# Three of six table chunks from high and low f32r halves in place of fp32 matmuls

## The chip, the cores and the metric

The kernel runs on the 8 cores of one Trainium2 chip. Each core has one batch element and does the whole program for it. The metric is the device time in microseconds of the slowest core. On each core TensorE (PE) multiplies, ScalarE (ACT) and VectorE (DVE) move and transform, GpSimd (POOL) adds and gathers, and SyncE (SP) and ScalarE issue the DMAs.

## The reference

Cross attention over a window of 9 keys for each query, and a feed-forward layer with binarized weights, each added to its input. What the change touches is the first line: the compressed keys `kv_c`, from which each key row gets its rotary part and its value part.

```python
kv_c = kv @ W_kvc                      # (750, 1024) @ (1024, 256) for each batch element
q_c = layernorm(x) @ W_dq              # (224, 1024) @ (1024, 384)
k_rope = rope(kv_c @ W_kr)
scores = (q_nope . (kv_c @ W_uk) + rope(q_c @ W_qr) . k_rope) * scale   # 16 heads
attn = softmax(where(seg - 8 <= key <= seg, scores, -1e30))
x = x + (attn @ (kv_c @ W_uv)) @ W_o
x = x + layernorm(x) @ (sign(W) * mean|W|).T + bias
```

Everything is float32.

## The kernel before

The program is written by hand: one instruction stream for each engine, in program order, held together by semaphores. An engine that waits for a semaphore does nothing of what stands behind.

It begins with a key table. The 750 context rows are cut into 6 chunks of 125 (`CK`). A chunk of the context (`CTX[:, c, :]`, 128 x 1000) is the stationary side of 8 matmuls (`KD`), the 256 columns of `W_kvc` (`KVW`) the moving side; L1023 is that matmul, in plain fp32, and its product is 125 x 256 in PSUM. In the loop from L1014 TensorE also turns the rows of the chunk before (`turn_rows`, L1001, after the third of the eight) and multiplies them by `W_kr` (`rope_rows`, L1011, after the seventh). After chunk 3 TensorE multiplies the column sums of x by ones for the layer norm's mean (L1032) and spreads the segment numbers over partitions (L1035). After chunk 5 it goes on to the W_dq matmuls (L1052), which first wait until five chunks' rows have been rotated (`row_rt`), then at each pair of blocks until the mean is subtracted. The eight heads' pairs, the attention and the projections follow.

ScalarE runs the loop from L467. For each chunk it copies the product out of PSUM (`ROW`, L470, counted in `row_full`), copies the turned rows (`ROW_T`, L474) and issues the store of the chunk before to the table in HBM (`store_rows`). Ahead of the loop stands one copy, the identity (L465), which waits for its DMA.

VectorE runs the loop from L760. At chunk c it rotates the rows of chunk c - 1 (`row_rotate`, L755, two instructions). Other work is laid between by hand: at c = 2 `segments()` (L687 to L690) and the sums over x (`x_sums()`, L740, L742, L744), at c = 3 the first half of the window mask (L712 to L717) and the five subtractions of the mean (L650), at c = 4 the second half of the mask (L719 to L724) and the key index (L697 to L704). After the loop come the sums of squares (L660, L662, L664) and the rotation of chunk 5's rows. GpSimd finishes the rotation (L378) and adds up the rows (L371).

SP's queue issues the loads in one order: W_kvc in four pieces, ctx chunks 1, 2 and 3, x, the small constants, ctx chunks 4 and 5 (all ctx chunks L296), then the weights, 8 slots in a ring, each load after the eighth waiting until TensorE has used its slot (L307). ctx chunk 0 is issued by ScalarE in four pieces.

Later stages already split their operands: for a product of f32r operands a high half (the value as f32r) and a low half (the rest) are made, and the helper `three` (L964 to L967) issues high by high, high by low and low by high.

```python
def three(out_, whi, wlo, xhi, xlo, first, final):
    pe.matmul(out_, whi, xhi, start=first, stop=False)
    pe.matmul(out_, whi, xlo, start=False, stop=False)
    return pe.matmul(out_, wlo, xhi, start=False, stop=final)
```

Of the kernel before, what the change touches and what calls it, by code (L numbers as in the profile page):

```python
# [39 lines left out]
CK = 125  # L40
# [59 lines left out]
DVE_GROUPS = (0, 1, 3)  # L100
HALF_M = KD // 2
FIRST = 4

C_ID = 0
C_ONE = C_ID + 128
# [38 lines left out]
def program(nc, x, ctx, seg, segg, kvc, kr, dq, uq, uk, qr, uv, wo, ff, ffn, bias, cst, pre, out):  # L144
# [5 lines left out]
    with es:  # L150
        def sb(name, shape, dt=f32):
            return es.enter_context(nc.sbuf_tensor(name, shape, dt))
# [6 lines left out]
        def sem(name):  # L159
# [7 lines left out]
        R1 = under("split", [128, SPLIT_N], f32r)  # L167
        R1F = sb("split_f32", [128, SPLIT_N])
        KVW_F = R1F[:, 0:KVW_N]
        KVW = R1F[:, 0:KVW_N].rearrange("p (k n) -> p k n", k=KD)  # L170
        CTX = R1F[:, KVW_N:KVW_N + CTX_N].rearrange("p (c n) -> p c n", c=NC)
        QL = R1[:, 0:2 * KV * H * N].rearrange("p (s d g h q) -> p s d g h q", s=2, d=KV, g=NGRP, h=H)
# [55 lines left out]
        WRAW = sb("w_raw", [128, NW, UW])  # L228
        WHI = sb("w_high", [128, NW, UW], f32r)
        C = sb("consts", [128, CW])  # L230
        PERM = sb("perm", [128, 128], f32r)
        IDENT_R = sb("ident_r", [128, 128], f32r)
        MV = sb("mask", [128, NGRP * KG], bf16)
# [23 lines left out]
        ff_dma = [sem(f"ff_dma{i}") for i in range(FF_LOADS)]  # L257
        names = (
            "clear qr_clear qr_lo_pool pt_clear idx_seg idx_mm idx_chain idx_ready mask_ready perm_ready "
            "tab_mm row_full row_t_mm row_t rope_mm row_rt row_rope mean_sum mean_mm mean_full mean_clear "  # L260
            "w_hi_act w_hi_dve w_hi_pool w_lo_pool w_lo_dve w_sign w_used "
            "x_sum x_chain ln_mean_mm ln_sub ln_sq ln_sqpart ln_sqsum ln_var_mm ln_std ln_ve ln_inv ln_n1 ln_n2 ln_rstd y_hi y_lo y_lo_pool "
            "qc_f nope_hi nope_lo rp_hi rp_lo swap_mm rope_t1 rope_t2 rope_sum qr_hi qr_lo abs_mm ql_hi ql_lo "
# [161 lines left out]
        def _(act):  # L425
# [38 lines left out]
            act.wait_ge(ident_dma, 16)  # L464
            act.activation(IDENT_R[:, :], IDENT, ACT.Copy).then_inc(S["perm_ready"], 1)  # L465

            for c in range(NC):  # L467
                e = c % 2
                act.wait_ge(S["tab_mm"], c + 1)
                act.activation(ROW[0:CK, c, :], PS[0:CK, 6 + e, 0:KVC], ACT.Copy).then_inc(S["row_full"], 1)  # L470
                act.wait_ge(S["row_t_mm"], c + 1)
                if c:
                    act.wait_ge(S["rope_mm"], c)
                act.activation(ROW_T, PS[:, 0, 0:KV * CK].rearrange("p (k n) -> p k n", k=KV), ACT.Copy).then_inc(S["row_t"], 1)  # L474
                if c:
                    store_rows(c - 1)
                if c == 2:
                    act.wait_ge(pre_dma, 48)
                    act.activation(PERM[:, :], PRE[:, P_PERM:P_PERM + 128], ACT.Copy).then_inc(S["perm_ready"], 1)
                if c == NC - 2:  # L480
                    norm_square(0)
# [139 lines left out]
        def _(dve):  # L621
# [124 lines left out]
            def row_rotate(c):  # L746

                e = c % 2
                dve.wait_ge(S["rope_mm"], c + 1)
                if c >= 2:  # L750
                    dve.wait_ge(S["row_rope"], c - 1)
                dve.wait_ge(table_dma, 16)
                for w in range(2):
                    cs = C[0:CK, C_KCS + R * c + HALF * w:C_KCS + R * c + HALF * (w + 1)]
                    ins = dve.tensor_tensor(RT[0:CK, e, w, :].rearrange("p (a n) -> p a n", a=2),  # L755
                                            PS[0:CK, rope_bank(c), 0:R].rearrange("p (a n) -> p a n", a=2),
                                            cs[:, None, :].to_broadcast([CK, 2, HALF]), ALU.mult)
                ins.then_inc(S["row_rt"], 1)

            for c in range(NC):  # L760
                e = c % 2
                if c:
                    row_rotate(c - 1)
                if c == 2:
                    segments()
                    x_sums()
                if c == 3:
                    window_mask(0)
                    for i in range(NG):
                        norm_center(0, i, 2)  # L770
                if c == 4:
                    window_mask(1)
                    key_index()
# [189 lines left out]
        def _(pe):  # L963
# [50 lines left out]
            for c in range(NC):  # L1014
                e = c % 2
                if c:
                    pe.wait_ge(ctx_dma[c], 16)
                if c >= 2:
                    pe.wait_ge(S["row_full"], c - 1)
                for k in range(KD):  # L1020
                    if c == 0 and k % (KD // FIRST) == 0:
                        pe.wait_ge(first_dma[k // (KD // FIRST)], 32)
                    last = pe.matmul(PS[0:CK, 6 + e, 0:KVC], CTX[:, c, CK * k:CK * (k + 1)], KVW[:, k, :], start=(k == 0), stop=(k == KD - 1))  # L1023
                    if c and k == 2:
                        turn_rows(c - 1)
                    if c and k == 6:
                        rope_rows(c - 1)
                last.then_inc(S["tab_mm"], 1)
                if c == 3:

                    pe.wait_ge(S["x_sum"], 1)
                    pe.matmul(psn(2), ONES, XSUM[:, 0, :], start=True, stop=True).then_inc(S["ln_mean_mm"], 1)  # L1032
                    pe.wait_ge(pre_dma, 48)
                    pe.wait_ge(S["idx_seg"], 1)
                    pe.matmul(PS[:, 5, 0:NT], PRE[0:TQ, P_E:P_E + 128], SEG_F[0:TQ, 0, 0:NT], start=True, stop=True).then_inc(S["idx_mm"], 1)  # L1035
# [315 lines left out]
```

## Time and profile before

| | us |
|---|---|
| median of 3 runs | 216.66 |
| lowest, highest | 216.19, 217.53 |
| the profiled execution | 217.63 |
| span of its slowest core (core 6) | 215.8 |
| spans of the eight cores | 211.7 to 215.8 |
| TensorE busy, share of the span | 196.4, 91% |
| VectorE busy | 130.3, 60% |
| ScalarE busy | 108.8, 50% |
| GpSimd busy | 90.0, 42% |

The profile is of one execution and its page is of core 6; the times of a row count from the start of that core's span. A busy share is a mean over stages with different limits, so it doesn't tell what a change in one stage is worth. In a timeline the duration of a matmul reaches to its modelled end, past the start of the next one: the distance from start to start is what a matmul costs in a row of them.

### The profile page before, as it was taken

How to read it: one execution, taken by the hardware profiler on the slowest of the kernel's cores; microseconds unless marked ns; L12 is line 12 of the kernel's file. 1: busy time of each engine (PE TensorE's matmuls, PEld its weight loads, DVE VectorE, ACT ScalarE, POOL GpSimd, SP SyncE). 2: the span in 40 equal slices, each digit the busy share in tenths (PEclk: the TensorE clock that was granted, in tenths of full speed). 3: DMA queues.
4: the chain of work that ended last, by engine and by line, in shares of the span. 5: the costliest groups of instructions: out<-in, count | busy, mean ns of one | idle time of the engine just before them, and what ended most of it. 6: DMA issues, size and time to landing. Idle time of an engine off the chain costs nothing.

```text
span 215.8 us, 3655 instructions; the slowest of 8 cores (211.7 to 215.8 us)
## 1 busy us (share of the span) xinstructions
PE 196.4 (91%) x1289; PEld 183.7 (85%) x1289; DVE 130.3 (60%) x279; ACT 108.8 (50%) x232; POOL 90.0 (42%) x91
## 2 busy tenths in 40 slices
PE   0689999999999999878999998998999799999992
PEld 0468888899999999768999988998998798888992
DVE  0000688364698873848778875448123688797495
ACT  0211215432666664844777765457498744335350
POOL 9702324405647564269991000024242763422122
PEclk9999999999999999999999999999999999999999
DMA  5999952356879898493033314475999999300004
GB/s 115 254 305 337 335 196 70 107 147 171 246 222 255 237 277 262 135 291 92 3 99 99 100 18 171 128 183 140 271 313 307 318 330 319 137 0 0 3 29 143
DMA packets 19578, 38.67 MB, mean 179 GB/s; under 512 B 2425, under 2 KB 8296, under 8 KB 19560
## 3 DMA queue, kind: packets, MB, share of 16 engines
q1 hardware_dynamic: 16746, 33.23, 50.4%
q0 software_dynamic: 1024, 3.15, 5.3%
q10 hardware_dynamic: 1790, 2.06, 3.5%
q8 instruction: 10, 0.16, 0.3%
q14 instruction: 8, 0.07, 0.1%
HBM read 36.36 MB, written 2.07 MB: 178 GB/s over the span
## 4 chain that ended last, share of the span: by engine, by line
PE 64%; DMA 16%; DVE 8%; ACT 5%; issue 3%; POOL 2%; ACTq 0%; POOLq 0%
PE ps L1086 10%; DMA w_raw<-in_wo 9%; PE ps L1023 8%; PE ps L1230 7%; PE ps L1179 5%; DMA split_f<-in_ctx 5%; PE ps L1052 4%; PE ps L1148 4%; PE ps L1231 3%; PE ps L965 3%; PE ps L967 3%; PE ps L966 3%; DMA w_raw<-in_uk 2%; PE ps L1068 2%; PE ps L1271 2%
## 5 line engine op out<-in xcount | busy, mean ns | idle before, releaser
L354 POOL TENSOR_TENSOR w_low<-w_raw,w_high 128x512 fp32r<-128x512 f32 x32 | 43.4, 1359 | 72.5 <-ACT w_high L435 71.9
L1230 PE MATMUL ps<-heads_split,w_high 128*128 128x448 f32 x128 | 40.9, 378 | 2.1 <-POOL w_low L354 1.6
L435 ACT ACTIVATE w_high<-w_raw 128x512 fp32r<-128x512 f32 x40 | 24.9, 629 | 22.8 <-DMA w_raw<-in_wo 15.8
L1023 PE MATMUL ps<-split_f 128*125 128x256 f32 x96 | 27.1, 430 | 8.0 <-DMA split_f<-in_kvc 6.2
L1231 PE MATMUL ps<-heads_split,w_low 128*128 128x224 f32 x128 | 33.8, 264 | 0.0
L1023 PEld LDWEIGHTS ps<-split_f 128*125 128x125 f32 x96 | 19.4, 213 | 11.7 <-DMA split_f<-in_kvc 6.2
L1086 PE MATMUL ps<-parts,w_raw 128*128 128x224 f32 x144 | 28.6, 353 | 0.0
L1230 PEld LDWEIGHTS ps<-heads_split,w_high 128*128 128x128 f32 x128 | 24.0, 188 | 5.2 <-POOL w_low L354 2.4
L1086 PEld LDWEIGHTS ps<-parts,w_raw 128*128 128x128 f32 x144 | 26.6, 190 | 0.1
L634 DVE TENSOR_TENSOR w_low<-w_raw,w_high 128x512 fp32r<-128x512 f32 x16 | 13.4, 838 | 18.6 <-ACT w_high L435 18.3
L1231 PEld LDWEIGHTS ps<-heads_split,w_low 128*128 128x128 f32 x128 | 24.4, 191 | 0.0
L382 POOL DMA_INDIRECT gathered<-key_table,idx x16 | 15.6, 976 | 3.9 <-issue 3.2
L755 DVE TENSOR_TENSOR parts<-ps,consts 125x64 f32<-125x64 f32 x12 | 2.1, 219 | 24.7 <-PE ps L1011 24.7
L1271 PE MATMUL ps<-gathered_split,split 128*128 128x224 f32 x128 | 15.1, 277 | 0.3 <-POOL gathered_split L417 0.2
L1271 PEld LDWEIGHTS ps<-gathered_split,split 128*128 128x128 f32 x128 | 14.6, 192 | 0.6 <-POOL gathered_split L417 0.4
L1148 PE MATMUL ps<-split,parts_split 128*128 128x224 f32 x96 | 14.8, 288 | 0.3 <-DVE split L836 0.3
L1179 PE MATMUL ps<-probs_t,gathered 128*128 128x224 f32 x64 | 13.8, 356 | 0.8 <-ACT probs_t L563 0.8
L378 POOL TENSOR_TENSOR gathered<-parts 125x64 f32<-125x64 f32 x12 | 5.0, 436 | 22.4 <-DVE parts L755 22.4
L1148 PEld LDWEIGHTS ps<-split,parts_split 128*128 128x128 f32 x96 | 12.1, 192 | 0.7 <-DVE split L836 0.5
L1179 PEld LDWEIGHTS ps<-probs_t,gathered 128*128 128x128 f32 x64 | 11.4, 190 | 0.9 <-ACT probs_t L563 0.9
L873 DVE TENSOR_TENSOR split<-ps,split 128x448 fp32r<-128x448 f32 x16 | 9.7, 620 | 2.5 <-ACT split L568 1.9
L568 ACT ACTIVATE split<-ps 128x448 fp32r<-128x448 f32 x16 | 8.7, 545 | 3.5 <-PE ps L1179 2.9
(152 smaller groups left out, 420.3 us busy)
## 6 DMA issues: line engine op xcount, KB each, us to landing
w_raw<-in_wo SPq DMA_DIRECT2D x32, 256.0 KB
gathered<-in_ffn SPq DMA_DIRECT2D x8, 512.0 KB, 3.5
split_f<-in_ff SPq DMA_DIRECT2D x8, 512.0 KB, 6.8
w_raw<-in_uq SPq DMA_DIRECT2D x16, 192.0 KB
split_f<-in_ctx SPq DMA_DIRECT2D x5, 500.0 KB, 12.7
w_raw<-in_uk SPq DMA_DIRECT2D x8, 256.0 KB
w_raw<-in_uv SPq DMA_DIRECT2D x8, 256.0 KB
w_raw<-in_dq SPq DMA_DIRECT2D x6, 256.0 KB
```

Source lines behind the costliest of these rows:

```text
L354: pool.tensor_tensor(WLO[:, u % NW, 0:WIDTH[u]], WRAW[:, u % NW, 0:WIDTH[u]], WHI[:, u % NW, 0:WIDTH[u]].bitcast(f32), ALU.subtract).then_ ...
L382: pool.indirect_dma_start(out=G[:, t, :], out_offset=None, in_=table, in_offset=bass.IndirectOffsetOnAxis(ap=IDX[:, t:t + 1], axis=0)).the ...
L435: act.activation(WHI[:, u % NW, 0:WIDTH[u]], WRAW[:, u % NW, 0:WIDTH[u]], ACT.Copy).then_inc(S["w_hi_act"], 1)
L634: dve.tensor_tensor(WLO[:, u % NW, 0:WIDTH[u]], WRAW[:, u % NW, 0:WIDTH[u]], WHI[:, u % NW, 0:WIDTH[u]].bitcast(f32), ALU.subtract).then_i ...
L873: dve.tensor_tensor(CS[:, 1, :, t, :], ps2(pv_bank(t)), CS[:, 0, :, t, :].bitcast(f32), ALU.subtract).then_inc(S["cs_lo"], 1)
L1023: last = pe.matmul(PS[0:CK, 6 + e, 0:KVC], CTX[:, c, CK * k:CK * (k + 1)], KVW[:, k, :], start=(k == 0), stop=(k == KD - 1))
L1086: last = pe.matmul(dst, raw_tile(u, k), QCF[:, k, :], start=(k == 0), stop=(k == KC - 1))
L1148: pe.matmul(dst, KT[:, t % KTR, zk, w, :], queries, start=False, stop=False)
L1179: last = pe.matmul(psn(pv_bank(t), d), G[:, t, 2 * R + 128 * d:2 * R + 128 * (d + 1)], PT[:, t % PTR, :, :, :].rearrange("p h g q -> p (h ...
L1230: pe.matmul(out_, whi, x2, start=first, stop=False)
L1231: return pe.matmul(out_[:, 0:N], wlo, x2[:, 0:N], start=False, stop=final)
L1271: return pe.matmul(psn(ff_bank[m]), w, Y[:, k, z, :], start=(k == 0 and z == 0), stop=(k == KD - 1 and z == 1))
```

## The change

Chunks 3, 4 and 5 of the table (`SPLIT_FROM = 3`) are no longer multiplied in fp32. W_kvc is split once into `KVW_HI` and `KVW_LO`, in the space of the weights' high halves, which is free at that time; each of the three ctx chunks is split into `CTX_HI` and `CTX_LO`, in space of the "split" tile that is free too. ScalarE makes the high halves, VectorE the low halves: W_kvc ahead of their loops, chunk c + 2 at turn c of the loop (so chunks 3, 4 and 5 at c = 1, 2 and 3). On ScalarE the copy stands between the copy of the chunk's product and that of its turned rows, on VectorE right after the rotation. For these chunks TensorE waits for the low half (`part_lo`) and issues `three` for each of the 8 blocks, 24 matmuls in place of 8.

```diff
+SPLIT_FROM = 3
...
+        o = KVW_N + CTX_N
+        CTX_HI, CTX_LO = ([R1[:, o + KD * CK * (2 * c + z):o + KD * CK * (2 * c + z + 1)] for c in range(NC - SPLIT_FROM)] for z in range(2))
...
+        KVW_HI, KVW_LO = (WHI[:, 4 * z:4 * z + 4, :].rearrange("p b n -> p (b n)") for z in range(2))
...
             act.activation(IDENT_R[:, :], IDENT, ACT.Copy).then_inc(S["perm_ready"], 1)
 
+            for i in range(FIRST):
+                act.wait_ge(first_dma[i], 32)
+            act.activation(KVW_HI, KVW_F, ACT.Copy).then_inc(S["part_hi"], 1)
+
             for c in range(NC):
                 e = c % 2
                 act.wait_ge(S["tab_mm"], c + 1)
                 act.activation(ROW[0:CK, c, :], PS[0:CK, 6 + e, 0:KVC], ACT.Copy).then_inc(S["row_full"], 1)
+                if SPLIT_FROM <= c + 2 < NC:
+                    act.wait_ge(ctx_dma[c + 2], 16)
+                    act.activation(CTX_HI[c + 2 - SPLIT_FROM], CTX[:, c + 2, :], ACT.Copy).then_inc(S["part_hi"], 1)
                 act.wait_ge(S["row_t_mm"], c + 1)
...
+            dve.wait_ge(S["part_hi"], 1)
+            dve.tensor_tensor(KVW_LO, KVW_F, KVW_HI.bitcast(f32), ALU.subtract).then_inc(S["part_lo"], 1)
+
             for c in range(NC):
                 e = c % 2
                 if c:
                     row_rotate(c - 1)
+                if SPLIT_FROM <= c + 2 < NC:
+                    i = c + 2 - SPLIT_FROM
+                    dve.wait_ge(S["part_hi"], i + 2)
+                    dve.tensor_tensor(CTX_LO[i], CTX[:, c + 2, :], CTX_HI[i].bitcast(f32), ALU.subtract).then_inc(S["part_lo"], 1)
                 if c == 2:
                     segments()
                     x_sums()
...
-                    last = pe.matmul(PS[0:CK, 6 + e, 0:KVC], CTX[:, c, CK * k:CK * (k + 1)], KVW[:, k, :], start=(k == 0), stop=(k == KD - 1))
+                    if c < SPLIT_FROM:
+                        last = pe.matmul(PS[0:CK, 6 + e, 0:KVC], CTX[:, c, CK * k:CK * (k + 1)], KVW[:, k, :], start=(k == 0), stop=(k == KD - 1))
+                    else:
+                        if k == 0:
+                            pe.wait_ge(S["part_lo"], c - SPLIT_FROM + 2)
+                        high, low = (t[c - SPLIT_FROM][:, CK * k:CK * (k + 1)] for t in (CTX_HI, CTX_LO))
+                        columns = slice(KVC * k, KVC * (k + 1))
+                        last = three(PS[0:CK, 6 + e, 0:KVC], high, low, KVW_HI[:, columns], KVW_LO[:, columns], k == 0, k == KD - 1)
```

## Rows read from the trace of the kernel before

**Rows 1.** The page's chain that ended last, share of the span by engine.

```profile
PE 64%; DMA 16%; DVE 8%; ACT 5%; issue 3%; POOL 2%; ACTq 0%; POOLq 0%
```

**Rows 2.** Spans and granted clock of the cores: the slowest.

```profile
core 6: 215.8 us, clock 1.000
```

**Rows 3.** The chain in order of time, core 6: start us, us, what.

```profile
25.42 1.73 PE ps L1023 x8
...
32.57 0.36 DVE parts L755 x2
...
36.77 0.37 DVE parts L755 x2
...
37.18 1.40 PE ps L1052 x6
```

**Rows 4.** Timeline of PE, core 6: start us, us, instructions, idle time before.

```profile
11.78 5.21 PE L1023 MATMUL ps<-split_f 128*125 128x256 f32 x14 [1.81 <-DMA split_f<-in_ctx]
16.83 0.38 PE L1001 MATMUL ps<-consts,gathered 125*128 125x125 f32 x2
...
27.86 0.54 PE L1032 MATMUL ps<-gathered,consts 128*128 128x224 f32 x2
...
28.65 1.56 PE L1023 MATMUL ps<-split_f 128*125 128x256 f32 x6
```

**Rows 5.** Timeline of ACT, core 6.

```profile
14.43 0.31 ACT L465 ACTIVATE ident_r<-consts 128x128 fp32r<-128x128 f32 x1 [5.46 <-DMA consts<-in_cst]
15.59 0.38 ACT L470 ACTIVATE gathered<-ps 125x256 f32<-125x256 f32 x1 [0.86 <-PE ps L1023]
...
23.95 0.38 ACT L470 ACTIVATE gathered<-ps 125x256 f32<-125x256 f32 x1 [2.22 <-PE ps L1023]
...
34.93 1.70 ACT L446 ACTIVATE gathered<-gathered 128x1792 f32<-128x1792 f32 x1
```

**Rows 6.** Timeline of DVE, core 6.

```profile
23.74 0.15 DVE L687 CAST seg_f<-seg_i 14x16 f32<-14x16 int32 x1
...
24.36 1.10 DVE L740 TENSOR_TENSOR gathered<-x_sb 128x896 f32<-128x896 f32 x1
25.49 1.03 DVE L742 TENSOR_TENSOR gathered<-gathered 128x448 f32<-128x448 f32 x1
26.56 0.39 DVE L744 TENSOR_TENSOR gathered<-gathered 128x224 f32<-128x224 f32 x1
27.57 0.36 DVE L755 TENSOR_TENSOR parts<-ps,consts 125x64 f32<-125x64 f32 x2 [0.61 <-PE ps L1011]
...
32.57 0.36 DVE L755 TENSOR_TENSOR parts<-ps,consts 125x64 f32<-125x64 f32 x2 [0.34 <-PE ps L1011]
...
38.16 0.63 DVE L662 TENSOR_TENSOR gathered<-gathered 128x448 f32<-128x448 f32 x1
```

**Rows 7.** Line L296, issues from 11.9 to 13.5 us: ctx chunks 4 and 5.

```profile
L296 SPq DMA_DIRECT2D split_f<-in_ctx x2: 733/740/747, 12.0 to 12.8; - x2
...
DMA to landing us min/median/max: 13.3/13.8/14.2
```

**Rows 8.** Timeline of POOL, core 6.

```profile
24.48 1.58 POOL L371 TENSOR_TENSOR parts<-parts,gathered 125x256 f32<-125x256 f32 x1
...
28.56 0.72 POOL L371 TENSOR_TENSOR parts<-parts,gathered 125x256 f32<-125x256 f32 x1
```

**Rows 9.** Timeline of PE, f32r matmuls one by one: first and last of 11.

```profile
55.26 0.27 PE L966 MATMUL ps<-parts_split,w_high 128*128 128x224 f32 x1
...
56.38 0.28 PE L967 MATMUL ps<-parts_split,w_low 128*128 128x224 f32 x1
```

**Rows 10.** Timeline of PE on core 7.

```profile
12.12 1.21 PE L1023 MATMUL ps<-split_f 128*125 128x256 f32 x2 [2.87 <-DMA split_f<-in_ctx]
```

**Rows 11.** Core 7 by stretch: busy of five engines, PEclk, DMA, GB/s.

```profile
12.00:16.00 4.00, 3.88 (x9) 3.12 (x10) 0.00 (x0) 0.69 (x2) 0.00 (x0) 0.50 0.97 308
```

**Rows 12.** Waits of SP's queue over the span: total us, times, longest.

```profile
SPq L307 <- PE ps L967: 21.3, 16, 3.3
```

More of the change, by code:

```diff
@@ L169, in program @@
         KVW_F = R1F[:, 0:KVW_N]
+        o = KVW_N + CTX_N
+        CTX_HI, CTX_LO = ([R1[:, o + KD * CK * (2 * c + z):o + KD * CK * (2 * c + z + 1)] for c in range(NC - SPLIT_FROM)] for z in range(2))
+        assert o + 2 * KD * CK * (NC - SPLIT_FROM) <= SPLIT_N
         KVW = R1F[:, 0:KVW_N].rearrange("p (k n) -> p k n", k=KD)
@@ L259, in program @@
             "clear qr_clear qr_lo_pool pt_clear idx_seg idx_mm idx_chain idx_ready mask_ready perm_ready "
-            "tab_mm row_full row_t_mm row_t rope_mm row_rt row_rope mean_sum mean_mm mean_full mean_clear "
+            "part_hi part_lo tab_mm row_full row_t_mm row_t rope_mm row_rt row_rope mean_sum mean_mm mean_full mean_clear "
             "w_hi_act w_hi_dve w_hi_pool w_lo_pool w_lo_dve w_sign w_used "
```

## Prediction

> **What bounds the kernel now.** I read the page's chain by engine first: TensorE holds 64% of it, DMA 16%, VectorE 8% [rows 1]; the end is mostly TensorE's own work, so shortening its matmuls is worth something where TensorE is not itself waiting. The cores' spans come next: core 6 ends last, at 215.8 us, and all times below are its times [rows 2]. Then the chain in order of time around the changed loop, where the reader is to see a handover. Up to 32.57 it is TensorE's table matmuls; from 32.57 to 37.14 it is VectorE's, from the rotation of chunk 3's rows through the second half of the window mask and the key index to the rotation of chunk 4's rows at 36.77; only then do the W_dq matmuls (L1052) start, at 37.18 [rows 3]. So the stage is set by two engines in turn: TensorE until chunk 3's rows can be rotated, VectorE after it. Last I read the timelines of ScalarE and VectorE in this stage for the room that the splits can use [rows 5, 6].
>
> **The matmuls.** An fp32 matmul of 256 columns is two instructions; eight of them took 1.73 us, 0.216 each [rows 3], so a chunk of 16 costs 3.46 us. The new chunk is 24 f32r matmuls of 256 columns, which the trace lacks. The nearest are the f32r matmuls of 224 columns: 11 starts from 55.26 to 56.38, 0.112 us apart [rows 9]. Lower bound 0.112 each (no dearer for 32 more columns), 2.69 a chunk; upper bound in proportion to columns, 0.128, 3.07 a chunk. I take 3.07, the dearer: 0.39 saved per chunk (0.77 at the other bound). Chunk 5 counts for nothing, as VectorE's part of the chain covers it.
>
> **The splits.** ScalarE took 0.31 us for 128 columns and 1.70 for 1792 [rows 5], 0.835 ns a column, so the high half of a ctx chunk (1000 columns) costs 1.04 and that of W_kvc (2048) 1.91. VectorE's subtractions from SBUF took 1.10 us for 896 columns and 0.39 for 224 [rows 6], 1.06 ns a column: a low half costs 1.21, that of W_kvc 2.32.
>
> W_kvc: ScalarE is free from 14.74 [rows 5], its copy ends at 16.65 and the copy of chunk 0's rows, which began at 15.59, ends at 17.05. TensorE's turn of these rows stood at 16.83 [rows 4], so TensorE is about 0.25 late. VectorE's part ends at 19.0, before its first rotation. This 0.25 is swallowed below, since a later wait replaces it; without that it would count.
>
> Chunk 3: two chunks ahead there is room; its halves are ready near 22.7 and TensorE begins it near 24. Cost nothing: hidden by chunk 2's matmuls, and 2.3 us if that cover were gone.
>
> Chunk 4 is where it breaks. ScalarE splits it after the copy of chunk 2's rows, which ends at 24.33 [rows 5], and after the chunk has landed. Its load is issued at 12.0 and lands 13.3 later, at 25.3 [rows 7]. High half until 26.3, low half until 27.6 (with two handovers of 0.03). The code puts VectorE's wait for that high half ahead of `segments()` and `x_sums()`. These began at 23.74 without a wait and ended at 26.95 [rows 6]; now they begin at 27.6, 3.9 us later. Behind them stands TensorE: the mean matmul L1032, in front of chunk 4, needs their sum. It ran at 27.86 [rows 4]; with one shorter chunk it could come at 27.7 (27.86 + 0.25 - 0.39).
>
> The second sum, 448 columns, took 1.03 us where the same shape took 0.63 later [rows 6]; GpSimd's add of 1.58 us, started at 24.48, lay beside it [rows 8]. That add follows the rotation of chunk 1 and the copy of chunk 2, both on time, and so will be done before the sums start: I take 0.40 off. The sum is ready at 30.4, 3.5 late. TensorE stands idle from 27.7 to 30.4.
>
> From there VectorE has no gap left. Before, it idled 0.61 us ahead of the rotation at 27.57 and 0.34 ahead of that at 32.57 [rows 6]; both vanish. Chunk 5's low half adds 1.24 with its handover (its high half is done near 29.3: landed at 27.0 [rows 7], copied once chunk 3 is out). Sum at the rotation of chunk 4's rows: 3.87 - 0.40 - 0.61 + 1.24 - 0.34 = 3.76. That rotation moves from 36.77 to 40.5 and L1052 from 37.18 to 40.9.
>
> Is TensorE there in time? From 30.4 the two small matmuls take 0.79 (27.86 to 28.65 [rows 4]), each chunk 3.07 plus 0.72 for the turn and the rope of the rows before (the copies of chunks 0 and 2 began 8.36 apart [rows 5], 4.18 a chunk with 3.46 of matmuls): chunk 5 ends at 38.8, and the rows that the last rotation needs are there half a microsecond earlier. It has 2.1 us to spare before L1052, so the f32r price, at either bound, is worth nothing.
>
> ScalarE's table stores stand behind the new copies and leave a microsecond later; the gathers that read the table come after the whole stage, which covers it; uncovered it would cost 1.04. No DMA is added, and none is issued from a moved place. What follows L1052 is shifted whole: SP's weight loads wait for TensorE to use slots (16 waits on the line L967 alone, 21.3 us [rows 12]), so they move along.
>
> The profiled execution took 217.63 us, its span 215.8; with 3.8 it would be 221.4. The median of the runs is 0.97 below that execution, so I forecast 216.66 + 3.8 = **220.5 us**.
>
> One rule of the Trainium skill speaks against the change. The row: the sum of 448 columns that lay beside GpSimd took 0.40 longer [rows 6, 8]. The skill's page "SBUF — State Buffer", section "Who interferes with whom", says that a VectorE instruction with two SBUF inputs contends with a GpSimd instruction that reads SBUF, and that whichever starts second waits for the other to finish. The new low halves have two such inputs each, and GpSimd's rotation and sum (0.72 us at 28.56 [rows 8]) are released about when chunk 5's half starts; by that rule VectorE might wait 0.72 and the sum become 4.5, while with VectorE first it stays 3.8.
>
> **The rivals.** (1) TensorE's clock falls in its new idle times. On core 7 TensorE idled 2.87 us before 12.12 [rows 10] and was granted 0.50, the 1.2 GHz level, over the next 4 us [rows 11]; core 6 idled 1.81 before 11.78 [rows 4] and shows a full clock [rows 2]. The new waits, 2.7 us at the sum and 2.1 before L1052, lie between the two. Four microseconds at half cost 2.0: after the first wait the 2.1 to spare cover it, after the second they do not. Both, or a longer stretch, give 3.8 + 2.0, 222.5.
>
> (2) The delay is partly absorbed. DMA has 16% of the chain [rows 1]; if some weight loads came at a time of their own, TensorE's lateness would shorten its waits there. Against it stand SP's waits for TensorE [rows 12]. Also a chunk 4 that lands before 24.33 takes 0.95 away. It takes both to come under 1%: with 1.2 absorbed 216.66 + 3.8 - 0.95 - 1.2 = 218.3.
>
> (3) Not slower: VectorE keeps up, and TensorE's saving shows: 0.39 to 0.77 on chunk 3 and seven eighths of it on chunk 4, 0.7 to 1.4, so 215.3 to 216.0. It decides where the sum is ready by 27.7, which means chunk 4's low half done by 24.5; but its high half cannot start before 24.33 in ScalarE's order. I see no row for it, only an error in my reading of the waits.
>
> **The numbers.** Forecast 0.64; clock 0.20; absorbed 0.11; not slower 0.05. One per cent, about what a measurement of this kernel can tell from no change, is 2.17 us, up to 218.83. The first two end above it: slower 0.84; the third and most of the fourth are the same: 0.13; faster 0.03. Low end: the landing's 0.95 and another 0.4 of GpSimd's company fall away, 2.4, 219.1; I go to 218.9. High end: the 0.72 of the lock is inside the clock's case; 222.8 holds most of it. Together about 0.82.
>
> **What would show it.** Right: VectorE's low half of chunk 4 right before L687, near 27.6 on the slowest core; L1032 idle ahead for 2 to 3 us, waiting on VectorE L744; VectorE without gaps until L755 for chunk 4; L1052 near 41, waiting on L755; f32r starts 0.11 to 0.13 apart. Wrong: L1032 reached with no wait, L1052 before 38, or all this there and the span less than 2 us longer, which would mean absorption. A granted clock of 0.5 between 28 and 45 would tell the clock's case.

## The result, and the profile after

| | before | after |
|---|---|---|
| median of 4 runs each, on one chip | 216.58 | 219.93 |
| lowest, highest | 216.19, 217.53 | 218.89, 223.07 |
| ratio, with its 95% interval | | 1.015 [1.010, 1.020] |
| the profiled execution | 217.63 | 219.59 |
| span of its slowest core | 215.8 (core 6) | 217.7 (core 0) |

The kernel became 3.3 us slower, where 3.8 was forecast: 219.93 us for 220.5. The ratios, here and below, leave out executions far above the fastest of the same kernel, such as that of 223.07 us; the medians keep them. The cores of the changed kernel, span and mean granted clock (in place of [rows 2]):

```profile
core 0: 217.7 us, clock 0.982
...
core 5: 214.2 us, clock 0.990
core 6: 214.3 us, clock 1.000
```

The page's chain that ended last, share of the span by engine (in place of [rows 1]), and below it the same chain in order of time on core 0 (start us, us, what; in place of [rows 3]):

```profile
PE 61%; DMA 13%; DVE 11%; ACT 6%; SPq 4%; issue 4%; POOL 2%; POOLq 0%; ACTq 0%
```

```profile
9.19 13.46 DMA split_f<-in_ctx
22.67 1.05 ACT split L482
23.74 1.20 DVE split L782
...
27.20 0.40 DVE gathered L756
...
27.65 0.65 PE ps L1058 x2
...
33.49 0.35 DVE parts L767 x2
...
37.70 0.37 DVE parts L767 x2
...
38.11 1.40 PE ps L1078 x6
```

Before, the chain up to 32.57 was TensorE's own table matmuls. Now it comes in with the load of ctx chunk 4, goes through ScalarE's high half (L482) and VectorE's low half (L782) to the sum over x (L756), and only then to TensorE's mean matmul (L1058). VectorE's share of the chain is 11% where it was 8%. On core 1 ScalarE did not wait for that load: there the chain comes in by ScalarE's copy of W_kvc (L474) and the late turn of chunk 0's rows (L1020, 1.37 us late), and goes on as on core 0.

VectorE's timeline on core 0 (start us, us, instruction, idle time before and its releaser; in place of [rows 6]):

```profile
23.74 1.20 DVE L782 TENSOR_TENSOR split<-split_f,split 128x1000 fp32r<-128x1000 f32 x1 [1.78 <-ACT split L482]
24.86 0.16 DVE L699 CAST seg_f<-seg_i 14x16 f32<-14x16 int32 x1
...
26.54 0.63 DVE L754 TENSOR_TENSOR gathered<-gathered 128x448 f32<-128x448 f32 x1
27.20 0.39 DVE L756 TENSOR_TENSOR gathered<-gathered 128x224 f32<-128x224 f32 x1
27.51 0.35 DVE L767 TENSOR_TENSOR parts<-ps,consts 125x64 f32<-125x64 f32 x2
27.78 1.19 DVE L782 TENSOR_TENSOR split<-split_f,split 128x1000 fp32r<-128x1000 f32 x1
...
33.49 0.35 DVE L767 TENSOR_TENSOR parts<-ps,consts 125x64 f32<-125x64 f32 x2 [0.20 <-PE ps L1030]
...
37.70 0.36 DVE L767 TENSOR_TENSOR parts<-ps,consts 125x64 f32<-125x64 f32 x2
```

VectorE idles 1.78 us, makes chunk 4's low half, then does the segments and sums, with no gap from 23.74 on but 0.20 ahead of one rotation.

TensorE on core 0 (in place of [rows 4] and [rows 9]):

```profile
14.95 0.41 PE L1020 MATMUL ps<-consts,gathered 125*128 125x125 f32 x2 [0.84 <-ACT gathered L479]
...
22.01 0.28 PE L985 MATMUL ps<-w_high,split 128*125 128x256 f32 x1
...
22.84 0.28 PE L986 MATMUL ps<-w_high,split 128*125 128x256 f32 x1
...
27.65 0.65 PE L1058 MATMUL ps<-gathered,consts 128*128 128x224 f32 x2 [2.10 <-DVE gathered L756]
...
29.15 0.41 PE L984 MATMUL ps<-w_high,split 128*125 128x256 f32 x1
...
30.22 0.41 PE L986 MATMUL ps<-w_high,split 128*125 128x256 f32 x1
...
38.11 1.40 PE L1078 MATMUL ps<-gathered,w_raw 128*128 128x224 f32 x6 [0.75 <-DVE parts L767]
```

Three new waits stand there: 0.84 us at the first turn, 2.10 at the mean, 0.75 before W_dq. From 22.01 to 22.84 are seven steps of f32r matmuls, 0.119 each; from 29.15 to 30.22 five, 0.214 each. TensorE was slowed after its second wait. The windows of core 0 (stretch, its length, busy time and count of PE, PEld, DVE, ACT and POOL, then granted clock, DMA share, GB/s) show it:

```profile
24.00:28.00 4.00, 1.90 (x16) 1.64 (x14) 3.86 (x11) 1.48 (x3) 0.06 (x1) 1.00 0.92 326
28.00:32.00 4.00, 4.00 (x21) 3.75 (x20) 3.83 (x9) 0.38 (x1) 2.12 (x3) 0.60 0.23 83
32.00:36.00 4.00, 4.00 (x35) 4.00 (x35) 3.67 (x10) 1.20 (x3) 1.73 (x3) 0.97 0.14 45
```

**The same account for all cores.** Each core starts at a time of its own, so I count from when the turn of chunk 0's rows could have started (the start of L1020, less its wait). Each row below is worked out from eight timelines of TensorE in the profiled execution: "to W_dq" is up to the first W_dq matmul (L1078, before L1052; lowest and highest core, and the mean), "W_dq" from there to the first matmul of the heads' queries (L1112, before L1086). "After, once more" is the changed kernel run again, on the chip of the two runs with an early W_kvc below; about 1.015 was expected of it.

| kernel | to W_dq, cores | mean | W_dq, mean | sum less before's | ratio of times, 95% |
|---|---|---|---|---|---|
| before | 20.35 to 21.11 | 20.45 | 10.94 | 0 | |
| after | 22.78 to 24.19 | 23.68 | 11.13 | +3.4 | 1.015 [1.010, 1.020] |
| after, once more | 23.54 to 24.75 | 24.27 | 11.14 | +4.0 | 1.017 [1.010, 1.025] |

From the heads' queries to the end the cores take 163.6 to 167.7 us before and 164.2 to 168.6 after, 166.0 and 165.8 in the mean. So nothing of the delay is absorbed later: the whole loss lies in this stage.

### The profile page after: what moved, and what is told of

It reads as the page before. It is cut to its first block, busy times and chain, and to the rows that moved or that the text cites. A ratio compares the mean times of both kernels' runs of the same rounds, so it can differ in the third digit from the quotient of the medians.

```text
span 217.7 us, 3714 instructions; the slowest of 8 cores (214.2 to 217.7 us)
## 1 busy us (share of the span) xinstructions
PE 196.3 (90%) x1313; PEld 185.6 (85%) x1313; DVE 136.1 (63%) x283; ACT 113.5 (52%) x236; POOL 90.1 (41%) x91
## 3 DMA queue, kind: packets, MB, share of 16 engines
HBM read 36.36 MB, written 2.07 MB: 177 GB/s over the span
## 4 chain that ended last, share of the span: by engine, by line
PE 61%; DMA 13%; DVE 11%; ACT 6%; SPq 4%; issue 4%; POOL 2%; POOLq 0%; ACTq 0%
PE ps L1112 13%; DMA w_raw<-in_wo 7%; DMA split_f<-in_ctx 6%; PE ps L1256 6%; PE ps L1205 5%; PE ps L984 5%; PE ps L986 5%; PE ps L985 5%; PE ps L1078 4%; PE ps L1174 4%; PE ps L1257 3%; PE ps L1094 3%; PE ps L1297 2%; DVE gathered L974 1%; PE ps L1188 1%
## 5 line engine op out<-in xcount | busy, mean ns | idle before, releaser
L1256 PE MATMUL ps<-heads_split,w_high 128*128 128x448 f32 x128 | 42.5, 388 | 4.3 <-DVE w_low L646 3.7
L1257 PE MATMUL ps<-heads_split,w_low 128*128 128x224 f32 x128 | 34.6, 270 | 0.0
L440 ACT ACTIVATE w_high<-w_raw 128x512 fp32r<-128x512 f32 x40 | 24.9, 628 | 18.4 <-DMA w_raw<-in_wo 11.2
L1256 PEld LDWEIGHTS ps<-heads_split,w_high 128*128 128x128 f32 x128 | 24.9, 194 | 7.4 <-DVE w_low L646 4.3
L1112 PE MATMUL ps<-parts,w_raw 128*128 128x224 f32 x144 | 28.6, 353 | 0.0
L1112 PEld LDWEIGHTS ps<-parts,w_raw 128*128 128x128 f32 x144 | 26.6, 190 | 0.1
L1257 PEld LDWEIGHTS ps<-heads_split,w_low 128*128 128x128 f32 x128 | 25.2, 197 | 0.0
L646 DVE TENSOR_TENSOR w_low<-w_raw,w_high 128x512 fp32r<-128x512 f32 x16 | 14.7, 922 | 16.6 <-ACT w_high L440 16.3
L1043 PE MATMUL ps<-split_f 128*125 128x256 f32 x48 | 14.3, 450 | 6.2 <-DMA split_f<-in_kvc 6.2
L1043 PEld LDWEIGHTS ps<-split_f 128*125 128x125 f32 x48 | 10.2, 225 | 8.5 <-DMA split_f<-in_kvc 6.2
L383 POOL TENSOR_TENSOR gathered<-parts 125x64 f32<-125x64 f32 x12 | 5.8, 508 | 23.3 <-DVE parts L767 23.3
L773 DVE TENSOR_TENSOR w_high<-split_f,w_high 128x2048 fp32r<-128x2048 f32 x1 | 2.3, 2292 | 13.8 <-ACT w_high L474 13.8
L1078 PE MATMUL ps<-gathered,w_raw 128*128 128x224 f32 x48 | 9.9, 356 | 0.8 <-DVE parts L767 0.8
```

Of the source, the lines that this page charges most:

```text
L440: act.activation(WHI[:, u % NW, 0:WIDTH[u]], WRAW[:, u % NW, 0:WIDTH[u]], ACT.Copy).then_inc(S["w_hi_act"], 1)
L646: dve.tensor_tensor(WLO[:, u % NW, 0:WIDTH[u]], WRAW[:, u % NW, 0:WIDTH[u]], WHI[:, u % NW, 0:WIDTH[u]].bitcast(f32), ALU.subtract).then_i ...
L1078: last = pe.matmul(psn(qc_bank[m]), raw_tile(u, t % 4), CEN[:, k, :], start=(k == 0), stop=(k == KD - 1))
L1112: last = pe.matmul(dst, raw_tile(u, k), QCF[:, k, :], start=(k == 0), stop=(k == KC - 1))
L1256: pe.matmul(out_, whi, x2, start=first, stop=False)
L1257: return pe.matmul(out_[:, 0:N], wlo, x2[:, 0:N], start=False, stop=final)
```

## The experiments

The kernels are compared with the kernel before on the same chip, by ratio; the table at the end of the section sums them up in the columns above.

**Where VectorE's order is the cause.** Leave away the two low halves that stand in VectorE's way, with their matmuls kept:

```diff
-                if SPLIT_FROM <= c + 2 < NC:
+                if c + 2 == SPLIT_FROM:
...
-                            pe.wait_ge(S["part_lo"], c - SPLIT_FROM + 2)
-                        high, low = (t[c - SPLIT_FROM][:, CK * k:CK * (k + 1)] for t in (CTX_HI, CTX_LO))
+                            pe.wait_ge(S["part_lo"], 2)
+                            pe.wait_ge(S["part_hi"], c - SPLIT_FROM + 2)
+                        high, low = (t[:, CK * k:CK * (k + 1)] for t in (CTX_HI[c - SPLIT_FROM], CTX_LO[0]))
```

> The changed kernel without the low halves of chunks 4 and 5 on VectorE (TensorE uses chunk 3's low half in their place, so this part of the product is left out); ScalarE's copies, the landing of chunk 4 and all 24 matmuls a chunk stay. Theory (VectorE's two subtractions and their place are the loss): the sum is on time, VectorE's stretch is that of the kernel before, the turn's wait of 0.8 is paid back by the shorter chunks 3 and 4; 216.6, within 0.6 of the kernel before. Rival (ScalarE's copies and the landing): 219 or more.

Ratio 0.999 [0.994, 1.004]: the whole loss is gone, though ScalarE's splits, the W_kvc split and all f32r matmuls are still there. TensorE on core 0:

```profile
27.03 0.54 PE L1059 MATMUL ps<-gathered,consts 128*128 128x224 f32 x2
...
36.03 1.40 PE L1079 MATMUL ps<-gathered,w_raw 128*128 128x224 f32 x6 [0.97 <-DVE parts L767]
```

The mean matmul (here L1059) has no wait. TensorE waits 0.97 us for the rotation of chunk 4's rows. Two effects cancel here. VectorE no longer idles for TensorE ahead of its rotations (0.61 and 0.34 before [rows 6]), so the two cores with no wait at the first turn come to W_dq after 19.41 and 19.51 us, 0.8 to 0.9 less than the 20.35 of most cores before. On the other six the turn is 0.63 to 1.39 us late and takes that back; the mean is 20.29, for 20.45. VectorE's two subtractions, 1.2 us each, are thus the cause of the 3.3 us, together with the wait for the high half in front of the first.

**Is the f32r price worth nothing?** The same halves, with TensorE multiplying in fp32 as before:

```diff
-                        last = three(PS[0:CK, 6 + e, 0:KVC], high, low, KVW_HI[:, columns], KVW_LO[:, columns], k == 0, k == KD - 1)
+                        last = pe.matmul(PS[0:CK, 6 + e, 0:KVC], CTX[:, c, CK * k:CK * (k + 1)], KVW[:, k, :], start=(k == 0), stop=(k == KD - 1))
```

> The changed kernel with all its splits and waits, but chunks 3 to 5 multiplied in plain fp32 as before; the halves are made and not used. Theory (f32r's price is worth nothing here): TensorE's chunks 4 and 5 get 0.6 us longer each and its idle time before the W_dq matmuls (2.0 where the clock stays full) shrinks by as much; time 219.9, up to 220.6 if the clock falls after the wait for the sum. Rival (the shorter matmuls do save time on the path): 1.2 to 1.8 us slower than the changed kernel, 221.1 to 221.7.

Ratio 1.014 [1.005, 1.023] beside 1.015 for the change. On six of the eight cores 0.77 to 0.87 us of waiting for VectorE is still left ahead of W_dq, with the dearer matmuls. On cores 3 and 4 nothing is left; there the clock fell after the mean's wait. Core 4:

```profile
29.27 1.11 PE L1056 MATMUL ps<-gathered,consts 128*128 128x224 f32 x2 [1.98 <-DVE gathered L756]
...
30.85 2.92 PE L1047 MATMUL ps<-split_f 128*125 128x256 f32 x6
...
41.94 1.40 PE L1076 MATMUL ps<-gathered,w_raw 128*128 128x224 f32 x6
```

Six instructions of 0.22 us at the full clock span 2.7 us here. So in its own stage the shorter matmul is worth nothing while the clock holds, and is a reserve where it falls.

**One low half less.** Chunk 5 in fp32, with no halves:

```diff
-                if SPLIT_FROM <= c + 2 < NC:
+                if SPLIT_FROM <= c + 2 < NC - 1:
...
-                    if c < SPLIT_FROM:
+                    if c < SPLIT_FROM or c == NC - 1:
```

> The changed kernel with chunk 5 left in fp32 and not split. Theory: its low half (1.2 us on VectorE) lies wholly on the path and its shorter matmuls are wholly hidden behind VectorE; 1.2 us faster than the changed kernel, 218.7 (ratio 1.010), to 219.3 where the clock falls after the wait for the sum. Rival (chunk 5's half is hidden as chunk 3's is): unchanged, 219.9.

Ratio 1.015 [1.007, 1.023], so the 1.2 us expected did not come. The two cores with a full clock show a gain: core 1 comes to W_dq after 22.58 us and core 7 after 21.93, sooner than any core of the changed kernel (22.78 to 24.19). On the six whose clock fell after the mean's wait, fp32 chunk 5 made TensorE the last: they reach W_dq with no wait, after 23.5 to 24.9 us. Taking VectorE's work away helps only as far as TensorE keeps up.

**Put the sums ahead of the low half.** Only VectorE's order changes:

```diff
+                if c == 2:
+                    segments()
+                    x_sums()
                 if SPLIT_FROM <= c + 2 < NC:
...
-                if c == 2:
-                    segments()
-                    x_sums()
```

> The changed kernel with one step moved: VectorE does the low half of chunk 4 behind the segments and the sums over x, not ahead of them. Theory (VectorE's order sets the stage): TensorE's wait at the mean matmul (2.1 us on core 0 of the changed kernel) shrinks under 0.5; the two low halves still lie ahead of the rotation of chunk 4's rows, 2 x 1.23, less the gaps of 0.61 and 0.34 that they fill, and the turn of chunk 0's rows still waits 0.8 for ScalarE's copy of W_kvc: the W_dq matmuls come 2.0 to 2.4 us later than in the kernel before in place of 3.65. Time about 218.7 us, ratio 1.008 to 1.012. Rival (the delay comes from the landing of chunk 4 and ScalarE's copies, whatever VectorE's order): no change from the changed kernel, 219.9, ratio 1.015.

Ratio 1.016 [1.006, 1.027]; the gain expected is missing. The first step held: the mean matmul has no wait on any core, and W_dq comes 2.4 us later than before (22.80 for 20.45), within the 2.0 to 2.4 expected, where the change had 3.2. Less its wait at the first turn, each of the eight cores comes to W_dq after 21.95 to 21.99 us: with the sums first nothing swallows the late turn, and it counts in full. But VectorE's later work is as long as before, and the wait now stands in one piece ahead of W_dq, 3.30 to 3.36 us on all eight cores. TensorE and the windows of core 1 (columns as above):

```profile
37.26 2.61 PE L1078 MATMUL ps<-gathered,w_raw 128*128 128x224 f32 x6 [3.34 <-DVE parts L767]
...
40.08 3.16 PE L1078 MATMUL ps<-gathered,w_raw 128*128 128x224 f32 x8
```

```profile
34.00:38.00 4.00, 0.74 (x2) 0.70 (x3) 3.65 (x14) 1.97 (x2) 1.52 (x2) 0.78 0.15 48
38.00:42.00 4.00, 4.00 (x13) 3.53 (x13) 1.22 (x3) 1.66 (x2) 1.87 (x3) 0.50 0.08 21
42.00:46.00 4.00, 4.00 (x20) 3.17 (x19) 0.69 (x3) 0.79 (x4) 0.59 (x2) 0.87 0.42 126
```

The clock falls to the 1.2 GHz level as W_dq starts. On seven cores W_dq takes 12.38 to 13.78 us instead of 10.94; on core 2, whose clock stayed at 1.00, it takes 10.94 and that core has the shortest span, 213.4. To see whether the clock is really what ate the gain, keep TensorE at work in that wait:

```diff
                 if m == 0:
+                    warm(30, 1)
                     pe.wait_ge(S["row_rt"], NC - 1)
```

> The run with the sums first, plus 30 matmuls of 128 columns on the identity, with a product that nothing reads, in TensorE's wait of 3.3 us ahead of the W_dq matmuls (0.106 each, 3.2 us). In the run without them the W_dq stage took 12.4 to 13.8 us on seven cores and 10.94 on core 2, the only one whose clock did not fall after that wait; core 2 ended at 213.4, the others at 214.9 to 218.6. Theory (the clock took back what the earlier sum gave): the W_dq stage takes 10.94 on all cores, 1.7 us faster than without, 218.7, ratio 1.007 to 1.010. Rival (the moved low half is worth nothing whatever the clock does): 220.5.

Ratio 1.010 [1.002, 1.018]. TensorE on core 1: the fillers, L991, cover the wait, and W_dq runs at its full pace behind them.

```profile
33.82 2.96 PE L991 MATMUL ps<-ident_r 128*128 128x128 f32 x25
36.82 1.40 PE L1079 MATMUL ps<-gathered,w_raw 128*128 128x224 f32 x6
38.06 0.38 PE L1020 MATMUL ps<-consts,gathered 125*128 125x125 f32 x2
```

W_dq takes 10.89 to 10.95 us on all eight cores, 1.7 less than the mean of 12.64 without the fillers. That shows the clock's part in the stage; the two ratios, 1.016 and 1.010, have intervals that overlap. The 2.5 us that are left in the stage are VectorE's longer chain, about 1.6 (the soonest core, with no wait at the turn, comes to W_dq after 21.97 for 20.35 before), and the late turn, 0.78 in the mean of the eight cores.

**Keep the W_kvc split off the first turn.** ScalarE's copy behind the copy of chunk 0's turned rows, VectorE's behind its first rotation:

```diff
-            for i in range(FIRST):
-                act.wait_ge(first_dma[i], 32)
-            act.activation(KVW_HI, KVW_F, ACT.Copy).then_inc(S["part_hi"], 1)
...
                 act.activation(ROW_T, PS[:, 0, 0:KV * CK].rearrange("p (k n) -> p k n", k=KV), ACT.Copy).then_inc(S["row_t"], 1)
+                if c == 0:
+                    for i in range(FIRST):
+                        act.wait_ge(first_dma[i], 32)
+                    act.activation(KVW_HI, KVW_F, ACT.Copy).then_inc(S["part_hi"], 1)
...
                 if c:
                     row_rotate(c - 1)
+                if c == 1:
+                    dve.wait_ge(S["part_hi"], 1)
+                    dve.tensor_tensor(KVW_LO, KVW_F, KVW_HI.bitcast(f32), ALU.subtract).then_inc(S["part_lo"], 1)
```

> The changed kernel with the split of W_kvc moved: its high half behind the copy of chunk 0's turned rows, its low half behind VectorE's first rotation. In the changed kernel the turn of chunk 0's rows waited 0.7 to 1.4 us on six of eight cores, and from there to the W_dq matmuls took 23.7 to 24.2 us with that wait, 22.8 and 23.0 on the two cores with little of it. Theory (the wait counts in full, it is not swallowed by the later one): no wait at the turn, 22.6 to 23.0 on all cores, 0.9 us faster, 219.0 (ratio 1.011). Rival (swallowed by the wait for the sum, as the prediction said): 219.9.

Ratio 1.017 [1.011, 1.023]. The turn has no wait, but the mean's wait grew to 1.85 to 2.55 us, and W_dq came after 23.0 to 26.7 us. Three engines of core 0, VectorE, GpSimd and ScalarE:

```profile
18.90 2.28 DVE L778 TENSOR_TENSOR w_high<-split_f,w_high 128x2048 fp32r<-128x2048 f32 x1
21.10 1.32 DVE L782 TENSOR_TENSOR split<-split_f,split 128x1000 fp32r<-128x1000 f32 x1
```

```profile
19.07 3.53 POOL L383 TENSOR_TENSOR gathered<-parts 125x64 f32<-125x64 f32 x2 [9.37 <-DVE parts L767]
```

```profile
23.25 0.38 ACT L475 ACTIVATE gathered<-ps 125x256 f32<-125x256 f32 x1 [3.53 <-POOL gathered L383]
```

GpSimd's rotation, 0.59 us when alone, lasted as long as the two subtractions, 3.53, and so on all eight cores (3.52 to 3.53). ScalarE, which waits for the rotated rows before it stores them, stood as long, and the copies of the next chunks were late. The new cost is at least as large as the wait that it was to remove.

The other way round, the copy of W_kvc, its high half, is made in four pieces as they land, ahead of the identity's copy, so that it is out of the way of the turn:

```diff
+            for i in range(FIRST):
+                n = KD // FIRST * KVC
+                act.wait_ge(first_dma[i], 32)
+                ins = act.activation(KVW_HI[:, n * i:n * (i + 1)], KVW_F[:, n * i:n * (i + 1)], ACT.Copy)
+            ins.then_inc(S["part_hi"], 1)
             act.wait_ge(ident_dma, 16)
...
-            act.activation(KVW_HI, KVW_F, ACT.Copy).then_inc(S["part_hi"], 1)
```

> The changed kernel with ScalarE's high half of W_kvc made in four pieces, each as its load lands, ahead of the identity's copy, in the time in which ScalarE waited for that; VectorE's low half stays ahead of its loop, so GpSimd is not held up as in the run with the weights late. Theory (the turn's wait of about 1.1 us counts where chunk 4 has landed by the time its copy can start, and is swallowed where it has not): no wait at the turn; from the turn to the W_dq matmuls 22.6 to 23.6 us in place of 23.7 to 24.2; 0.3 to 0.8 us faster than the changed kernel in the same call. Rival (wholly swallowed): the same as the changed kernel in this call.

Ratio 1.020 [1.012, 1.028], and 1.017 [1.010, 1.025] for the change on the same chip: no gain that the times can show, though the turn has no wait on any core. In the stage W_dq comes 0.4 us sooner than in the change on that chip (23.84 for 24.27), about half of the turn's mean wait there, 0.76. The rest of the wait went to the load of ctx chunk 4, here ScalarE on core 3:

```profile
23.66 1.04 ACT L483 ACTIVATE split<-split_f 128x1000 fp32r<-128x1000 f32 x1 [1.53 <-DMA split_f<-in_ctx]
```

On seven cores ScalarE waits 0.26 to 2.07 us for that load; in the change it waited on two the first time, 0.19 and 0.47, and on six the second time, 0.19 to 1.00. Counted from the free turn, chunk 4's high half starts after 8.4 us in the mean here, and after 8.4 and 8.8 in the two profiles of the change. The landing and the late turn stand side by side, and the later one counts; taking away one alone gives little.

**Take work off VectorE's chain.** First on the kernel before: `window_mask(0)` behind the rotation of chunk 5's rows, `window_mask(1)` ahead of the last `query_scale`:

```diff
-                    window_mask(0)
...
-                    window_mask(1)
...
             row_rotate(NC - 1)
+            window_mask(0)
...
             for m in range(KC):
+                if m == KC - 1:
+                    window_mask(1)
                 query_scale(m)
```

> The kernel before with the two halves of the window mask moved on VectorE behind the rotation of chunk 5's rows, where it waits for other engines. Theory: VectorE hands over 2 us sooner, but TensorE's own fp32 chunks end only 0.2 us before L1052 starts: 0.2 us, ratio 0.999, the same. Rival (VectorE's stretch is what the kernel before waits for): 1.5 to 2 us faster, ratio 0.992.

Ratio 0.996 [0.990, 1.002]; to W_dq takes 20.26 us on all cores, 0.09 less. Without its mask VectorE waits for TensorE again; alone the mask's move is worth almost nothing. Then the same move in the changed kernel, together with the sums first and W_kvc's halves late (three of the diffs above):

> The changed kernel with three moves at once: segments and sums ahead of chunk 4's low half, the split of W_kvc behind the copy of chunk 0's turned rows, the two halves of the window mask behind the rotation of chunk 5's rows. Theory (the three f32r chunks are worth 0.6 us each as soon as VectorE has room): TensorE waits nowhere in the table, from the turn of chunk 0's rows to the W_dq matmuls 18.5 to 19.0 us where the kernel before has 20.35; 1.4 to 1.9 us faster than before, ratio 0.991 to 0.994. Rival (VectorE stays the bound, or the f32r chunks cost what fp32 costs): ratio 1.000 or above.

Ratio 0.994 [0.988, 1.000], W_dq after 18.8 to 20.4 us. GpSimd's 3.5 us are still in this one. Last, with W_kvc's high half early in place of late:

> The early high half of W_kvc, the sums ahead of chunk 4's low half, and the two halves of the window mask behind the rotation of chunk 5's rows. Theory: VectorE has room, so the f32r chunks show: from the turn to the W_dq matmuls 18.5 us where chunk 4 lands early, up to 19.6 where its landing is late, against 20.35 before; 0.8 to 1.8 us faster than before, ratio 0.992 to 0.996. Rival (TensorE's stage gains nothing from f32r): ratio 1.000.

Ratio 0.981 [0.973, 0.990]. It rests on three of seven executions; by the medians of all it is 216.26 to 217.89, 0.993. TensorE on core 0, the mean matmul and W_dq without a wait:

```profile
24.82 0.54 PE L1060 MATMUL ps<-gathered,consts 128*128 128x224 f32 x2
...
33.05 1.40 PE L1080 MATMUL ps<-gathered,w_raw 128*128 128x224 f32 x6
```

W_dq comes after 18.65 to 19.84 us, 0.5 to 1.7 less than before. With the masks moved alone TensorE's fp32 work took 20.26 without a wait, and all eight cores are below that: here the shorter matmuls reach the end of the stage on every core. That is under 1% of the time. The rest of the 0.981 I can't show from the stage, and the profiled execution, at 220.97 us, was the longest of the seven; I take the sign as shown and the size as open.

| kernel | to W_dq, cores | mean | W_dq, mean | sum less before's | ratio |
|---|---|---|---|---|---|
| two low halves left away | 19.41 to 20.93 | 20.29 | 10.94 | -0.2 | 0.999 |
| halves made, fp32 matmuls | 22.62 to 27.09 | 24.22 | 10.94 | +3.8 | 1.014 |
| chunk 5 not split | 21.93 to 24.93 | 23.58 | 10.94 | +3.1 | 1.015 |
| sums first | 21.98 to 23.16 | 22.80 | 12.64 | +4.1 | 1.016 |
| sums first, wait filled | 21.97 to 24.03 | 22.96 | 10.93 | +2.5 | 1.010 |
| W_kvc's halves late | 23.00 to 26.65 | 24.64 | 10.94 | +4.2 | 1.017 |
| W_kvc's high half early | 22.77 to 24.94 | 23.84 | 10.94 | +3.4 | 1.020 |
| before, masks later | 20.26 to 20.27 | 20.26 | 10.95 | -0.2 | 0.996 |
| sums first, W_kvc late, masks later | 18.83 to 20.35 | 19.76 | 10.94 | -0.7 | 0.994 |
| sums first, W_kvc early, masks later | 18.65 to 19.84 | 19.25 | 10.94 | -1.2 | 0.981 |

The order of the sums is that of the ratios but for small steps, so one stage carries the case.

## Where the prediction was right, and where a size was off

**The place and the mechanism: right.** VectorE's low half of chunk 4 in front of `segments()` and `x_sums()`, TensorE behind their sum: without the low halves of chunks 4 and 5 the loss is gone.

**The sum: right on the profiled core.** Counted from the free turn, at 16.83 before [rows 4] and 14.95 - 0.84 = 14.11 after:

| | before | after | later by | forecast |
|---|---|---|---|---|
| segments start (23.74 [rows 6]; 24.86) | 6.91 | 10.75 | 3.84 | 3.87 |
| mean matmul (27.86 [rows 4]; 27.65) | 11.03 | 13.54 | 2.51 | 2.54 |
| rotation of chunk 4's rows (36.77 [rows 3]; 37.70) | 19.94 | 23.59 | 3.65 | 3.76 |
| first W_dq matmul (37.18 [rows 3]; 38.11) | 20.35 | 24.00 | 3.65 | 3.76 |

Over the eight cores the last line is 3.2 in the mean (23.68 - 20.45), a little under the forecast, as is the time: 3.3 us for 3.8. The absolute times of the text did not come, W_dq at 38.11 in place of 40.9, because core 0 could turn chunk 0's rows 2.72 us sooner than the core that I had read.

**The prices.** ScalarE's high half 1.04 and VectorE's low half 1.20, for 1.04 and 1.21 forecast. The second sum without GpSimd beside it took 0.63, the row at 26.54, as the term of -0.40 had it. VectorE's two gaps of 0.61 and 0.34 vanished but for 0.20. The f32r matmul of 256 columns, 0.119, lies between the bounds 0.112 and 0.128; I took the dearer, and the fp32 run shows that it did not matter to the time (1.014 for 1.015), though on the two cores whose clock fell there the slack was used up.

**Two terms were mis-sized, and they share one place.** The turn of chunk 0's rows was to be 0.25 late; on six cores it was 0.66 to 1.37 late, 0.84 on the slowest (on the other two 0 and 0.22). ScalarE's own timeline on core 0 gives the reason:

```profile
12.42 0.31 ACT L470 ACTIVATE ident_r<-consts 128x128 fp32r<-128x128 f32 x1 [5.41 <-DMA consts<-in_cst]
12.64 1.89 ACT L474 ACTIVATE w_high<-split_f 128x2048 fp32r<-128x2048 f32 x1
14.44 0.36 ACT L479 ACTIVATE gathered<-ps 125x256 f32<-125x256 f32 x1
...
22.67 1.04 ACT L482 ACTIVATE split<-split_f 128x1000 fp32r<-128x1000 f32 x1 [0.19 <-DMA split_f<-in_ctx]
```

The copy of W_kvc began as soon as the identity had landed, and the identity lands at a time of its own on each core: its copy begins 1.7 us before the turn could start here (12.42 to 14.11), and 2.4 before on the core that I had read (14.43 [rows 5] to 16.83 [rows 4]). In return the landing of chunk 4, forecast at 0.95, made ScalarE wait 0.19 here, 0.47 on core 3 and nothing on six cores. By issue and time to landing the load came 8.5 us after the free turn here, as forecast (25.3 - 16.83 = 8.5). On cores 1, 2, 4 and 7 it came after 7.8 to 8.6; with their turn 1.10 to 1.37 late ScalarE came no sooner (8.5 to 8.8). On cores 5 and 6 it came after 7.1 and 7.8, the turn was 0 and 0.22 late, and W_dq came after 22.78 and 22.96, the least of the eight.

The text held that the turn's lateness is swallowed below, since a later wait replaces it, and that without that wait it would count. Both held in the main: the run with the early W_kvc got back 0.4 us of a mean wait of 0.76, and with the sums first the wait counted in full. The two terms stand in each other's place, 0.84 + 0.19 for the 0.95, and so the sum came out. That is luck in part: on four cores the turn is later than the 0.95, and with neither term, on cores 5 and 6, the delay up to W_dq is 2.4 to 2.6 us in place of 3.65.

**The wait before W_dq: right where the clock held.** Forecast 2.1, measured 2.02 to 2.03 on cores 4, 6 and 7. On the other five it was 0.75 to 0.78, since TensorE, slowed after the first wait, had used the rest. That is the first half of rival (1): the clock fell and the 2.1 to spare covered it. Its second half, the clock lost at W_dq, came on core 4 alone, where the window from 38 to 42 us has a clock of 0.58 and W_dq took 12.45 us:

```profile
38.00:42.00 4.00, 3.73 (x13) 3.40 (x14) 2.24 (x5) 0.65 (x2) 2.59 (x3) 0.58 0.01 2
```

Core 4 was not the slowest, so it did not set the time.

**The other rivals.** Absorption (2): refuted, with 165.8 us behind the stage for 166.0, in the mean of the cores. The sign that I had named for it, a span less than 2 us longer, did come, 217.7 for 215.8, and misled: core 0 could turn its rows 2.72 us sooner than core 6 before (14.11 for 16.83), then the stage took 3.7 more and what follows 1.0 more (168.6 for 167.7). The spans of two slowest cores compare two starts as well. Not slower (3): its condition, the sum ready by the time TensorE comes, was made true by putting the sums first, and the kernel was still 1.6% slower. It asked too little: TensorE's saving shows only where VectorE's whole chain up to the rotation of chunk 4's rows is shortened as well, as in the last two runs.

**The rule weighed against the trace: agrees.** The Trainium skill, "SBUF — State Buffer", section "Who interferes with whom", has a VectorE instruction with two SBUF inputs and a GpSimd instruction that reads SBUF wait for each other, the second for the first. GpSimd on core 0 of the changed kernel:

```profile
22.05 0.60 POOL L383 TENSOR_TENSOR gathered<-parts 125x64 f32<-125x64 f32 x2 [2.83 <-DVE parts L767]
...
27.94 1.49 POOL L383 TENSOR_TENSOR gathered<-parts 125x64 f32<-125x64 f32 x2 [4.59 <-DVE parts L767]
```

VectorE's low half of chunk 5 starts at 27.78, GpSimd's rotation at 27.94, and it takes 1.49 for 0.60. VectorE came first, so GpSimd paid, off the path, and the 4.5 us that the rule would have given with GpSimd first did not come. VectorE paid once, behind GpSimd's next addition (0.72 us from 29.39): L726, an instruction with two SBUF inputs, took 0.67 us from 29.49, for the 0.25 of its counterpart before. It added nothing to the sum, as before the change the same addition (28.56 [rows 8]) stood beside the next instruction, L715, which took 0.92 us and takes 0.45 now (L727).

## What to carry to other kernels

An operand split that spares TensorE work is paid on ScalarE and VectorE, in their program order: look first at what stands behind the new instruction on its engine and who waits for that, and only then at the price of a matmul. When two waits lead to the same instruction (here a late turn and a landing), removing one shows little; move or remove both, and shorten the chain that ends last with them. A wait moved to just ahead of a dense stretch of matmuls can cost more than it saves, because the clock that falls there is paid in that stretch (here 0.9 us saved up to W_dq, 1.7 paid in it).

## What the runs showed that I had not expected

- Waits of 1.2 to 3.4 us cost TensorE its clock on some cores and not on others, in one execution: after 3.3 us ahead of W_dq seven cores fell to the 1.2 GHz level and one did not; after 1.8 to 2.4 us at the mean, five of the changed kernel's eight fell; in the run with fp32 matmuls, after 1.2 to 2.4 us there, two of eight did (1.17 and 1.98 us). The price was 1.4 to 2.8 us in W_dq where nothing covered it, and nothing in the time where 2 us of slack lay behind.
- One subtraction on VectorE can hold GpSimd's short work for its whole length: 3.53 us for 0.59, behind two in a row; and through GpSimd it held ScalarE.
- The turn of chunk 0's rows could have started between 14.1 us (core 0) and 16.8 us (core 3) in one execution of the changed kernel, and the wait ahead of it was 0 on core 5 and 1.37 on core 1. A term read from one core, whatever its size, can be another on the core that ends last.
